# Adaptive-norm transformer block on one core: second-half row maxima, unpacking steps, an early Exp and more idle products

**Trace summary.** How to read it: one execution, slowest core, us unless ns; L and a number is a source line. 1 busy time by engine, 2 the same in 40 slices (tenths; PEclk the granted TensorE clock), 3 DMA queues, 4 the chain that set the end, 5 groups by cost and what they waited for, 6 DMA issues and landing times. The chain is left out here.

```text
span 221.7 us, 3054 instructions
## 1 busy us (share of the span) xinstructions
PE 198.0 (89%) x1041; PEld 161.4 (73%) x1041; DVE 128.7 (58%) x238; ACT 98.2 (44%) x161; POOL 69.6 (31%) x64
## 2 busy tenths in 40 slices
PE   7899988979658599998979799999899999999991
PEld 2798658547436268787867698898588888888891
DVE  0547575839583538898979886633933233233234
ACT  2213435536331868446262447644252543543420
POOL 4326932490150356000021000441615615615200
PEclk9956996969958799999999999999999999999999
DMA  6999665200000000000000000000020000000002
GB/s 207 351 298 261 207 216 188 97 0 3 0 0 0 1 0 3 0 0 1 3 0 0 0 0 3 1 0 1 13 85 1 0 0 0 0 0 0 3 0 95
DMA packets 4765, 11.31 MB, mean 51 GB/s; under 512 B 560, under 2 KB 1744, under 8 KB 4624
## 3 DMA queue, kind: packets, MB, share of 16 engines
q1 hardware_dynamic: 4336, 10.82, 15.5%
q10 hardware_dynamic: 416, 0.33, 0.5%
HBM read 10.09 MB, written 1.05 MB: 50 GB/s over the span
## 5 line engine op out<-in xcount | busy, mean ns | idle before, releaser
L928 PE MATMUL ps<-H,WS 128*128 128x512 f32 x384 | 95.9, 398 | 6.0 <-ACT wmod_flat L459 4.0
L928 PEld LDWEIGHTS ps<-H,WS 128*128 128x128 f32 x384 | 70.8, 191 | 22.1 <-ACT wmod_flat L459 5.0
L928 PEld LDWEIGHTS ps<-WS,IS 128*128 128x128 f32 x384 | 49.8, 191 | 3.2 <-issue 0.6
L928 PE MATMUL ps<-WS,IS 128*128 128x256 f32 x384 | 51.3, 283 | 0.4 <-DVE wmod_flat L781 0.2
L465 ACT ACTIVATE IS<-wmod_flat 128x512 fp32r<-128x512 f32 x32 | 20.2, 633 | 59.1 <-PE ps L928 33.1
L771 DVE TENSOR_TENSOR wmod_flat<-ps,wmod_flat 128x512 f32<-128x512 f32 x32 | 22.1, 689 | 29.6 <-PE ps L928 18.5
L299 DVE TENSOR_TENSOR IS<-wmod_flat,IS 128x512 fp32r<-128x512 f32 x32 | 22.3, 697 | 26.4 <-ACT IS L465 25.7
L308 POOL TENSOR_TENSOR WS<-wbuf,WS 128x1024 fp32r<-128x1024 f32 x10 | 23.9, 2389 | 36.6 <-ACT WS L444 36.6
L313 POOL TENSOR_TENSOR WS<-wbuf,WS 128x512 fp32r<-128x512 f32 x10 | 13.3, 1327 | 42.5 <-ACT WS L453 42.3
L459 ACT ACTIVATE wmod_flat<-ps 128x512 f32<-128x512 f32 x32 | 18.8, 586 | 5.9 <-PE ps L928 5.8
L547 POOL TENSOR_TENSOR rstd<-var,power 128x4 f32<-128x4 f32 x6 | 8.2, 1371 | 40.7 <-DVE var L629 33.5
(11 more groups left out here) (124 smaller groups left out, 218.6 us busy)
## 6 DMA issues: line engine op xcount, KB each, us to landing
wbuf<-packed SPq DMA_DIRECT2D x8, 384.0 KB, 17.4
wbuf<-scales SPq DMA_DIRECT2D x8, 384.0 KB
wmod_flat<-wmod SPq DMA_DIRECT2D x1, 1024.0 KB, 9.8
out<-head SPq DMA_DIRECT2D x4, 256.0 KB, 2.2
head<-x SPq DMA_DIRECT2D x1, 576.0 KB, 3.9
wmod_flat<-wmod SPq DMA_DIRECT2D x1, 512.0 KB, 5.6
head<-x SPq DMA_DIRECT2D x1, 512.0 KB, 7.4
rope_sb<-rope SPq DMA_DIRECT2D x2, 256.0 KB, 11.6
```

The costliest lines, as they stand in the source:

```text
L928: return pe.matmul(o, lhsT, rhs, start=start, stop=stop)
```

**Timings so far.**

| what | us |
|---|---|
| median of 3 runs | 223.62 |
| lowest, highest run | 221.26, 226.83 |
| the profiled execution, its time | 223.54 |
| its span (first to last instruction) | 221.7 |
| TensorE's mean granted clock in it | 0.938 |

**Task.**

```
mod = silu(c) @ wmod                                # six vectors of 256: sa, ca, ga, sb, cb, gb
h   = layernorm(x) * (1 + ca) + sa
c   = layernorm(h @ W_to_kv.T @ W_compress.T) * gamma + beta     # 1024 x 32
q, k, v = c @ Wq.T, c @ Wk.T, c @ Wv.T ; q, k = rope(q), rope(k)
o   = softmax(causal(q @ k.T / sqrt(32))) @ v
x   = x + ga * ((o @ W_comp2lat.T) @ (W_to_kv + W_out_res.T) + b)
h   = layernorm(x) * (1 + cb) + sb
g, u = h @ Wg.T, h @ Wu.T                           # 2048 columns each
x   = x + gb * ((gelu(g) * u) @ Wd.T)
```

**Patch.**

1. **DVE, half 1's maxima.** `split_v(1)` moves ahead of the norm of half 0, `decode(1, 1, 2)` into the wait for the transposes, and `decode(1, 3)` ahead of `inter_low(0)`. The first four maxima stand ahead of `inter_full(1)`, the last four behind it and ahead of `inter_low(1)`; the step between them is gone from there.
2. **DVE, unpacking.** Eight steps (groups 2 and 3) are done by the end of half 1's exponentials, two ahead of each `probs_low` of an even block, where it was one or none. `steps_before(n)` becomes max(8, 2n + 2): no step in unit 2, two in each of units 3 to 10, none in unit 11.
3. **ACT.** The order of `gelu`, `inter_hi`, `split_gu` and `split_d` of units 0 and 1 stays as it was (the loop is written out). Behind them comes one Exp of two columns, whose result is not used.
4. **POOL.** `add_bias(1)` (four additions) stands ahead of the low parts of the odd blocks.
5. **PE, half 0.** Block 3 of `key_scores(0)` gets a bank of its own and is issued with the other three, ahead of `attend(0, 0)`.
6. **PE, idle products.** 40 `stay_warm` products where there were 19: 3 behind `transpose1(0)`, 2 behind each of the first two `mod_columns`, 1 behind `project_qkv(0)`, 2 ahead of `scores(0)`, 1 more ahead of `key_scores(0)`, 3 ahead of `attend(0, 0)`, 1 ahead of `attend(0, 1)`, 2 ahead of `output(0)`, 4 more ahead of `stack_qk(1)`.

```diff
@@ -63,7 +63,7 @@
 N_LN1, N_LNC, N_LN2 = 0, 2, 4
 DECODE_STEPS = 4
 EARLY = 2
-STEPS_AT_START = 4
+STEPS_AT_START = 8
 H1_UNIT = 12
@@ -258,6 +258,10 @@
             return 4 * h + (q % 4 if h else pieces(0)[q][0])
+        def key_bank(h, b):
+
+            return b if h == 0 and b < 3 else 4 if h == 0 else 4 + b % 3
+
         def low_maker(k):
             pool = k >= HT and k % 2
@@ -389,7 +393,7 @@
                     if k >= RING:
                         act.wait_ge(*low_maker(k - RING))
                         act.wait_ge(pv_done, k - RING + 1)
-                    src = ps[:, 4 * h + b % 3, c0:HALF]
+                    src = ps[:, key_bank(h, b), c0:HALF]
                     act.activation(PF[:, k % RING, c0:], src, ACT.Exp, scale=SCALE).then_inc(p_full, 1)
                     act.activation(PH[:, k % RING, c0:], src, ACT.Exp, scale=SCALE).then_inc(p_hi, 1)
@@ -490,10 +494,13 @@
             norm2_h0((2, 3))
             stage_h0()
             qk_high(1)
-            for n in range(2):
-                gelu(n, n, False)
-                inter_hi(n, n, False)
-                (split_gu, split_d)[n](1, 1)
+            gelu(0, 0, False)
+            inter_hi(0, 0, False)
+            split_gu(1, 1)
+            gelu(1, 1, False)
+            inter_hi(1, 1, False)
+            split_d(1, 1)
+            act.activation(silu_t[:, 1, :], silu_t[:, 0, :], ACT.Exp)
             spread(3)
             max_rows(1)
             exps(1, 0, 2 * HT)
@@ -594,9 +601,9 @@
             gate_floor(gb_b[:], gb_b[:]).then_inc(gb_ready, 1)
             low_gu(pool, 1, 1, 1)
             low_d(pool, 1, 1, 1)
+            add_bias(1)
             for b in range(1, 2 * HT, 2):
                 probs_low(pool, 1, b, b + 1)
-            add_bias(1)
             rsqrt(N_LN2 + 1)
             pool.wait_ge(wgu_lo, GROUPS)
             pool.wait_ge(wd_lo, GROUPS)
@@ -760,7 +767,7 @@
             def steps_before(n):
-                return STEPS_AT_START + 2 * (n - 2)
+                return max(STEPS_AT_START, 2 * n + 2)
             def inter_full(n, b, later=True):
                 dve.wait_ge(up_done, n + 1)
@@ -849,24 +856,24 @@
                 bn(i)
             aggregate(0, N_LN2)
             rotate(1)
+            split_v(1)
             dve.wait_ge(rstd_ready[N_LN2], 1)
             dve.scalar_tensor_tensor(nbias[:], mv[:, 0:HT, 0], -1.0, rstd[:, N_LN2, :], ALU.mult,
                                      ALU.mult).then_inc(nbias_ready, 1)
             norm2(0, (0, 1))
+            decode(1, 1, 2)
             stage_h0()
-            split_v(1)
             split_qk(1)
-            decode(1, 1, 3)
+            decode(1, 2, 3)
             inter_full(0, 0, False)
+            decode(1, 3)
             inter_low(dve, 0, 0, False)
-            decode(1, 3)
+            row_max(1, 0, HT)
             inter_full(1, 1, False)
+            row_max(1, HT, len(pieces(1)))
             inter_low(dve, 1, 1, False)
-            row_max(1, 0, HT)
-            decode_more(0, 1)
-            row_max(1, HT, len(pieces(1)))
             for b in range(0, 2 * HT, 2):
-                decode_more(min(4, 1 + b // 2), min(4, 2 + b // 2))
+                decode_more(b, b + 2)
                 probs_low(dve, 1, b, b + 1)
             for n in range(2, UNITS + 2):
@@ -965,6 +972,7 @@
             pe.wait_ge(idle_ready, 1)
             stay_warm(WC_B, 10)
             transpose1(0)
+            stay_warm(WC_B, 3)
             pe.wait_ge(a64_in, 16)
             for k in range(KT):
@@ -974,6 +982,7 @@
             pe.wait_ge(silu_ready, 1)
             pe.wait_ge(wmod_in[0], 16)
             mod_columns(bank(CA_B, KT), CA, False).then_inc(moda_done, 1)
+            stay_warm(5, 2)
             pe.wait_ge(wsum_ready, 1)
             mm(bank(WO_B, D), a64[:, A_LAT:A_LAT + 4 * DC], wsum[:]).then_inc(wo_done, 1)
@@ -1051,13 +1060,13 @@
                 c0 = first_col(h, b)
                 pe.wait_ge(m_ready, h + 1)
                 pe.wait_ge(ones_ready, 7)
-                if b >= 3:
+                if b >= 3 and h:
                     pe.wait_ge(p_full, k - 2)
                     pe.wait_ge(p_hi, k - 2)
                 diag = b >= HT * h
-                last = mm(ps[:, 4 * h + b % 3, c0:HALF], KS[:, P * b:P * (b + 1)], QS[:, h, c0:], True, not diag)
+                last = mm(ps[:, key_bank(h, b), c0:HALF], KS[:, P * b:P * (b + 1)], QS[:, h, c0:], True, not diag)
                 if diag:
-                    last = mm(ps[:, 4 * h + b % 3, c0:c0 + P], identb[:], maskb[:, 1, :], False, True)
+                    last = mm(ps[:, key_bank(h, b), c0:c0 + P], identb[:], maskb[:, 1, :], False, True)
                 last.then_inc(st_done, 1)
             def attend(h, b, k):
@@ -1152,29 +1162,32 @@
             transpose_c(0)
             project_c(1, 0, 2)
             project_qkv(0)
+            stay_warm(5, 1)
             stack_qk(0)
             project_c(1, 2, HT)
+            stay_warm(5, 2)
             scores(0, 0, HT)
             max_rows(0)
-            stay_warm(0, 2)
-            key_scores(0, 0, 0)
-            key_scores(0, 1, 1)
-            key_scores(0, 2, 2)
+            stay_warm(0, 3)
+            for b, k in blocks(0):
+                key_scores(0, b, k)
             pe.wait_ge(var_ready[N_LNC + 1], 1)
             mod_columns(bank(MODB_B)[:, M_SB:M_SB + KT], SB, True)
+            stay_warm(5, 3)
             attend(0, 0, 0)
-            key_scores(0, 3, 3)
+            stay_warm(5, 1)
             attend(0, 1, 1)
             attend(0, 2, 2)
             attend(0, 3, 3)
             mod_columns(bank(MODB_B)[:, M_CB:M_CB + KT], CB, True).then_inc(modb_done, 1)
             transpose_c(1)
+            stay_warm(5, 2)
             output(0)
             pe.wait_ge(modb_ready, 2)
             products(bank(MODB_B)[:, D:2 * D], [(silu[:, k:k + 1].to_broadcast([P, P]), wmod_b[:, k, (GB - 2) * D:(GB - 1) * D])
                                   for k in range(KT)]).then_inc(gb_done, 1)
             project_qkv(1)
-            stay_warm(7, 4)
+            stay_warm(7, 8)
             stack_qk(1)
             transpose2(0)
             gate_up(0, 0, 0, 0, 0, first=True, later=False)
```

**Outcome.** Faster: a run takes 5.8% less time than it did.

The changed kernel takes 210.56 us (median of 4 runs, 208.75 to 212.11) against 223.64 (median of 4, 221.26 to 226.83): a ratio of 0.942, 95% interval 0.930 to 0.954. The profiled execution took 208.75 us, its span is 206.9, TensorE's mean clock 0.975 (before: 223.54, 221.7 and 0.938). Runs of one and the same kernel differ by about 2%, and their mean clocks differ with them, so single runs closer than that tell nothing. Lines of the changed kernel are 4 to 9 higher than those of before.

What follows compares the result with a forecast made beforehand. PE was taken to bound the last 84 us, with waits between engines and low clock before. Gains of 7.5 + 0.7 + 0.5 + 4.8 + 2.0 = 15.5 took 223.5 to 208.0 us (206.5 to 209.5; range 204.5 to 212.5).

Steps and rivals of the forecast that it cites:

- part 1: Half 1's maxima: the reordered DVE work ends their transpose at 63.5 instead of 70.97 us, a gain of 7.5 us.
- The early Exp: ACT before half 1's exponentials: the 1.28 us table load moves ahead of the copy of the maxima, gaining 0.7 us.
- part 3: Units 3 to 12: two unpacking steps of lead stop the waits of `split_gu` and `gelu`, gaining 4.8 us (2.5 to 5.05).
- Part 2: Half 1's exponentials: eight unpacking steps done by their end fit into DVE's room, and the stretch gets 0.5 us shorter.
- Part 4: PE in half 0: block 3's earlier scores and 21 new idle products gain 2.0 us, between -1.7 and +5.2.
- 4 x 0.9 = 3.6 us more on DVE ... so it has room: Half 1's exponentials: four extra unpacking steps at 0.9 us each fit, as DVE was busy 6.31 of 12.56 us.
- the 12.06 of the forecast: Forecast length in us from the first exponential to `gate_up(3)`: 12.56 before, less 0.5.
- The predicted near miss of `inter_full` 9 to 11: Late units: DVE has `inter_full` ready only 0.1 to 0.4 us before PE wants it, so small delays show.
- idle products buy no clock: Rival for half 0: the new idle products only cost 1.7 us, giving 211.7 us; chance 0.18.
- the units stay bound by DVE: Rival for units 3 to 12: the gain there falls to 2 us, giving 210.8 us; chance 0.12.
- the moved maxima do not lead: Rival for half 1's maxima: POOL's low part holds `gate_up(2)` or ACT holds `gelu(1)`; 210.4 us if POOL took double; chance 0.07.

Runs made afterwards that it cites:

- the last kernel: Changed kernel with gb's gate behind half 1's attention, all low parts on DVE with single unpacking steps between, and six more idle products: median 207.63 us.

**Why the prediction was right.**

The time came out at 210.56 us, 2.6 above the 208.0 and inside 204.5 to 212.5, and the profiled execution, which took 208.75, had 14.8 us less span where the sum said 15.5. The parts hold better in part 1, the Exp and part 3 than in parts 2 and 4, whose errors of 1.9 us each cancel: that the sum comes so near is in part luck. In order:

- **Part 1, 7.5 forecast, 6.8 measured.** The chain held: last step of group 1, `split_gu`, `gelu(1)`, maxima, and the full clock in `gate_up(2)`. Most of the missing 0.7 is `h_low`, which I left at its old length; POOL's gate beside it added 0.55 us, and the kernel with the gate elsewhere reaches 12.25 us, a gain of 7.4.
- **The early Exp, 0.7 forecast, 0.71 measured** by taking it out. The figure of the Trainium skill (ScalarE: Activation LUTs, What ACT_TABLE_LOAD costs), load plus drain, would have made it 2.0 as an estimate; this trace shows the load alone.
- **Part 2, -0.5 forecast, +1.4 measured.** The step that failed is "4 x 0.9 = 3.6 us more on DVE ... so it has room". Count and place were right, the price was not: a step that meets a POOL subtraction takes up to 1.93 us. DVE went from 6.31 to 12.45 busy us, 6.1 more instead of 3.6, and became the bound. The row that could have told it was there: one subtraction of DVE at 76.04 us (shown below) took 1.28 us instead of 0.69, beside POOL's of 75.10. The Trainium skill (SBUF — State Buffer, SBUF: two separate sides) says that a DVE instruction with two SBUF inputs and a GpSimd instruction that reads SBUF hold a shared pair of ports for their whole length and block each other. The lengths agree: L760 began at 64.23, POOL's subtraction ended at 65.33, and L760 ended 0.82 us later, about its own length. Without POOL's subtractions the stretch took 13.03 us, so the collisions make 0.9 of the 1.9 us between forecast and result; the other 1.0 is not taken apart, and only the last kernel (12.23) came near the 12.06 of the forecast.

```profile
76.04 1.28 DVE L273 TENSOR_TENSOR PL<-PF,PH 128x512 fp32r<-128x512 f32 x1 [0.40 <-issue]
```

- **Part 3, 4.8 forecast, 4.66 measured.** PE-bound, as summed. The predicted near miss of `inter_full` 9 to 11 shows twice: `gate_up(10)` takes 3.32 us and `gate_up(12)` 3.20 instead of 2.91, since `inter_full(9)` and `(11)` begin 0.9 and 0.8 us behind them.
- **Part 4, 2.0 forecast, 3.9 in the profiled execution, 3.5 to 4.4 by the medians with 19 products.** The sign was right and the size was guessed between two ends. The first low stretch was not removed but begins later (12.1 instead of 10.4 us) and is shorter; those from 34 and from 44 us went. The kernel with 19 products gives only the former back, so the latter is not the products' doing.

The rivals: "idle products buy no clock" falls in the changed kernel by 3.5 us and more (in the kernel before it was not refuted); "the units stay bound by DVE" falls by the 42.49 us; "the moved maxima do not lead" falls, since POOL's low part was ready for `gate_up(2)` within 0.1 us of PE. Of the 2.6 us between median and forecast, 0.7 is in the sum, where the exponentials (1.9 off) and part 1 (0.7 off) were nearly paid back by part 4; the other 1.8 lie between the profiled execution, the fastest of four, and the median, and I had taken the two to agree, as they did for the kernel before.

**What to carry to other kernels.**

Before work is moved into an engine's idle time, look at what runs beside it, and price it by a row in which the two meet; here a DVE step that began within a POOL subtraction took about twice as long. When a wait on PE is taken away, add what it costs in clock behind it (here 1.3 to 2.0 us in `gate_up(2)` for a gap of 3.6 to 4.4). A step of lead for a queue whose head blocks others (`split_gu` ahead of `gelu`) can be worth more than it costs: the eight steps done early freed 4.6 us of stalls in the units and cost 1.4 us in the exponentials.

**What the runs showed of the hardware.**

- A `scalar_tensor_tensor` of 768 columns with two SBUF inputs took 0.95 us on DVE alone and 1.64 to 1.93 (over all kernels) when it began within a POOL subtraction; a subtraction of 512 columns 0.69 and up to 1.76 (in the kernel with the gate later); and POOL's of 128 columns 0.46 and 1.16.
- TensorE's clock fell at other moments in executions of the same instructions. The first 40 us are alike in the changed kernel, the one without the early Exp and the one with the gate later; it was at 1.2 GHz there from 12.1 to 18.9 us, from 13.4 to 20.3 and 23.7 to 27.1, and from 26.6 to 30.0. Ten runs of the changed kernel had mean clocks from 0.958 to 0.983 and took 207.4 to 212.2 us, the shortest at 0.983.
- Six idle products in a gap of 1.6 us kept TensorE at 2.4 GHz through the exponentials in both profiled kernels that had them; without them it was at 1.2 GHz for 3.4 us or more of the 22 from 58 us on in every other execution that was profiled.
